# Scoring attention heads in pairs and moving y ahead in the first step of a cross-attention and feed-forward kernel

**Profile.** The page is one execution under the profiler, slowest core; times in us unless marked ns, Lnnn a source line. Parts: engine busy times, 40 slices in busy tenths (PEclk is TensorE's granted clock), DMA queues, the critical chain, the costliest instruction groups (busy, mean ns, idle before and its releaser), DMA issues.

```text
span 1320.8 us, 23522 instructions
## 1 busy us (share of the span) xinstructions
PE 1287.4 (97%) x7705; PEld 1069.4 (81%) x7710; DVE 869.1 (66%) x2462; ACT 575.2 (44%) x1218; POOL 426.4 (32%) x464
## 2 busy tenths in 40 slices
PE   6799999999999999999999999999999999999998
PEld 4589878888888888888888888888888888888898
DVE  5878767676676766776676766767667776753312
ACT  5556445542545425543445534555354543421111
POOL 6779723322223312332123322232122331211111
PEclk8999999999999999999999999999999999999999
DMA  8699889794887859876697957979588875842353
GB/s 334 210 331 296 282 227 213 160 222 136 224 207 174 218 138 237 185 190 167 189 213 174 223 140 200 220 172 202 157 223 198 191 184 165 181 113 101 134 191 130
DMA packets 270888, 259.28 MB, mean 196 GB/s; under 512 B 183088, under 2 KB 213552, under 8 KB 270768
## 3 DMA queue, kind: packets, MB, share of 16 engines
q1 hardware_dynamic: 247888, 236.13, 67.0%
q10 hardware_dynamic: 22880, 21.65, 7.2%
HBM read 149.42 MB, written 20.97 MB: 129 GB/s over the span
## 4 chain that ended last, share of the span: by engine, by line
PE 89%; DVE 3%; POOL 2%; DMA 2%; issue 2%; ACT 1%; SPq 1%; ACTq 1%; DVEq 0%; POOLq 0%
PE gate_ps L1001 25%; PE up_ps L1001 25%; PE down_ps L979 25%; PE pv_ps L927 5%; PE score_ps L895 4%; PE turn_ps L863 2%; POOL dn_lo L1496 1%; DMA raw<-gu_dram 1%; DMA stacks<-gu_lo 1%; SPq L572 1%; ACTq L572 1%; PE pt_ps L908 1%; PE up_ps L979 0%; DVE x_pairs L1231 0%; POOL dn_lo L1486 0%
## 5 line engine op out<-in xcount | busy, mean ns | idle before, releaser
L1477 POOL TENSOR_TENSOR h_lo<-h_full,h_hi 128x512 fp32r<-128x512 f32 (+1 forms) x128 | 157.0, 1226 | 479.1 <-ACT h_hi L1386 479.1
L1309 ACT ACTIVATE probs<-probs,neg_max 128x128 f32<-128x128 f32 x502 | 206.3, 450 | 231.3 <-DVE neg_max L1153 228.7
L1386 ACT ACTIVATE h_hi<-h_full 128x512 fp32r<-128x512 f32 (+1 forms) x144 | 84.1, 584 | 330.5 <-DVE h_full L1215 329.8
L1001 PE MATMUL gate_ps<-yt_hi,gu_hi 128*128 128x512 f32 (+1 forms) x576 | 213.3, 370 | 1.9 <-DVE h_full L1207 1.0
L1001 PE MATMUL up_ps<-yt_hi,gu_hi 128*128 128x512 f32 (+1 forms) x576 | 212.6, 369 | 0.0
L1001 PE MATMUL gate_ps<-yt_lo,gu_hi 128*128 128x512 f32 (+1 forms) x576 | 212.6, 369 | 0.0
L1001 PE MATMUL up_ps<-yt_lo,gu_hi 128*128 128x512 f32 (+1 forms) x576 | 212.3, 369 | 0.0
L1001 PE MATMUL gate_ps<-yt_hi,gu_lo 128*128 128x512 f32 (+1 forms) x552 | 208.6, 378 | 0.0
L1001 PE MATMUL up_ps<-yt_hi,gu_lo 128*128 128x512 f32 (+1 forms) x552 | 207.6, 376 | 0.0
L979 PE MATMUL down_ps<-dn_hi,h_lo 128*128 128x512 f32 x498 | 197.9, 398 | 0.0
L979 PE MATMUL down_ps<-dn_hi,h_hi 128*128 128x512 f32 x498 | 197.1, 396 | 0.7
(11 more groups left out here) (140 smaller groups left out, 1986.5 us busy)
## 6 DMA issues: line engine op xcount, KB each, us to landing
gu_lo<-gu_lo_dram SPq DMA_DIRECT2D x128, 512.0 KB, 4.6
dn_lo<-dn_lo_dram SPq DMA_DIRECT2D x64, 512.0 KB, 4.0
stacks<-split SPq DMA_DIRECT2D x342, 64.0 KB, 2.5
stacks<-split ACTq DMA_DIRECT2D x318, 64.0 KB, 3.2
out_dram<-x_pairs SPq DMA_DIRECT2D x32, 256.0 KB, 4.4
ctx_in<-ctx_dram SPq DMA_DIRECT2D x15, 512.0 KB, 5.2
raw<-gu_dram SPq DMA_DIRECT2D x14, 512.0 KB, 6.0
x_pairs<-gu_dram SPq DMA_DIRECT2D x14, 512.0 KB, 6.8
```

The source lines that it names most:

```text
L1001: mm = pe.matmul((gate_ps, up_ps)[u][:, columns(step)], gu_lo_of(i, a)[:, u, k] if term == 2 else gu_hi[:, a, u, k], (yt_lo if term == 1 e ...
L1309: act.activation(p, p, ACT.Exp, bias=neg_max[:, heads(i, t) % 3, tile:tile + 1], scale=-1.0).then_inc(exp_done, 1)
L1386: act.activation(h_hi[:, j % per, columns(step)], h_full[:, j % 2, columns(step)], ACT.Copy).then_inc(h_hi_done, 1)
L1477: pool.tensor_tensor(h_lo[:, j % per, columns(step)], h_full[:, j % 2, columns(step)], h_hi[:, j % per, columns(step)].bitcast(F32), ALU.s ...
```

**Timings so far.**

| what | value |
|---|---|
| time, median of 3 runs | 1320.67 us (1319.61 to 1322.48) |
| the profiled execution | 1322.59 us, span 1320.8 us |
| TensorE (PE) busy | 1287.4 us, 97% of the span |
| VectorE (DVE) busy | 869.1 us, 66% |
| ScalarE (ACT) busy | 575.2 us, 44% |
| GpSimd (POOL) busy | 426.4 us, 32% |
| granted TensorE clock, mean | 0.993 |
| chain that ended last: PE / DVE / POOL / DMA | 89% / 3% / 2% / 2% |
| TensorE busy in the first 3 of 40 slices (33.0 us each) | 6, 7 and 9 tenths; 9 in nearly all others |

**Task.**

```python
x   = ...   # (16, 256, 512) float32, 16 batches
ctx = ...   # (16, 256, 512) float32: keys and values at once, 16 heads of 32
q = layernorm(x); k = v = ctx
scores = where(k_pos > q_pos, -inf, q @ k.T * 32 ** -0.5)      # causal, per head
x = x + softmax(scores) @ v
y = layernorm(x)
x = x + (silu(y @ w_gate.T) * (y @ w_up.T)) @ w_down.T         # 512 -> 2048 -> 512
```

**Modification.** FIRST scores two heads at a time (pair_scores), two ticks before they are masked, and waits only for the two banks that it writes. The lo part of a fill goes one tick later on VectorE, behind a mask. SECOND's first fill comes at its tick 1 instead of 0; at the seam of the steps VectorE takes the split of probabilities to the next tick's start, and y's turn and split stand at earlier parts. GpSimd makes the second low weight behind y's norm. The first 8 feed-forward products stand in tick 3, the rest 14 a tick from tick 4 as before. load_x_2 stands earlier in SyncE's order, and 18 instead of 14 warm-up matmuls, with 4 more behind the first turn, stand at the start.

```diff
@@
 TICKS = H_PAIR + 6
 MM_TICK = {4: 15, 2: 14}
 OVERLAP = 4
-WARM_FIRST = 14
+LEAD = 8
+WARM_FIRST = 18
+WARM_SCORES = 4
 WARM_TURN = 12
 WARM_PARTS = (0, 2)
 STACK_INC = 16 * 3
@@
                             turned={(31, 0): 0, (33, 0): 1, (36, 0): 2, (36, 1): 3},
                             split={(31, 2): 0, (33, 2): 1, (37, 1): 2, (37, 2): 3})
 SUMS_SECOND = (37, 2)
-TAIL_FIRST = Tail({(33, 1): 1}, {(34, 0): 2, (34, 1): 3}, {(34, 1): 2, (34, 2): 3}, {(34, 2): 2, (35, 0): 3})
+TAIL_FIRST = Tail({(33, 1): 1}, {(33, 2): 2, (34, 0): 3}, {(34, 0): 2, (34, 1): 3}, {(34, 0): 2, (34, 1): 3})
+SUBTRACTED_FIRST = {(34, 1): 2, (34, 2): 3}
 def tail(step):
     return TAIL_FIRST if step is FIRST else TAIL_SECOND if step is SECOND else TAIL
-SECOND_INPUT_STATS = {(6, 2): (1, 0), (7, 1): (1, 1), (18, 2): (2, 0), (19, 2): (2, 1)}
-SECOND_INPUT_MOMENTS = {(7, 2): 1, (20, 2): 2}
-SECOND_INPUT_NORM = {(9, 1): 1, (25, 1): 2}
+SECOND_INPUT_STATS = {(7, 1): (1, 0), (8, 0): (1, 1), (18, 2): (2, 0), (19, 2): (2, 1)}
+SECOND_INPUT_MOMENTS = {(8, 1): 1, (20, 2): 2}
+SECOND_INPUT_NORM = {(10, 0): 1, (25, 1): 2}
 def inputs_of(step):
@@
     def part_of(tiles, n):
         m = MM_TICK[len(tiles)]
+        if tiles == SECOND.fed and n < LEAD:
+            return OVERLAP - 1, 2 * n // LEAD
         start = ticks_of(SECOND)[0] if tiles == SECOND.fed else 0
+        n -= LEAD if tiles == SECOND.fed else 0
         t = min(n // m, TICKS - 1 - start)
         return t + start, min((n - m * t) // (m // 3), 2)
@@
         def fill_at(t, step):
+            if step is SECOND and t < 2:
+                return 1 if t == 1 else None
             if t % 4 == 0 and t in step.heads and t // 4 + 1 <= (3 if step is LAST_HEADS else FILLS):
                 return t // 4 + 1
@@
                     load_x(i, step)
                 if t - 1 in step.heads and not on_pe(step):
                     turn_probs(i, t - 1)
-                if step is SECOND and t == OVERLAP:
-                    load_x_2()
                 if t == 8 and step.batches >= 1:
                     load_batch(i, 1)
                 if step is SECOND and t == 10:
@@
                         sp.wait_ge(w_hi_done[owner], rounded_by(owner))
                 if t >= H_PAIR:
                     attention(1, t - H_PAIR, SECOND)
-            for n in range(2):
-                keep_gu_lo(n)
-                load_gu(n + 2)
+            keep_gu_lo(0)
+            load_gu(2)
+            load_x_2()
+            keep_gu_lo(1)
+            load_gu(3)
             keep_dn_lo(0)
             load_dn(1)
@@
         @block.tensor
         def _(pe):
-            def keep_busy(splits=0):
+            def keep_busy(splits=0, bank=turn_ps):
                 if splits:
                     pe.wait_ge(turn_lo_done, splits)
-                pe.matmul(turn_ps[:], ident[:].bitcast(BF16)[:, 0:P], mask[:].bitcast(BF16), start=True, stop=True)
+                pe.matmul(bank[:], ident[:].bitcast(BF16)[:, 0:P], mask[:].bitcast(BF16), start=True, stop=True)
             def turn_qk(i, g):
@@
                         mm = pe.transpose(turn_ps[:, (2 * n + tile) * P:(2 * n + tile + 1) * P], source, ident[:])
                 mm.then_inc(turned, 1)
-            def group_scores(i, g):
+            def pair_scores(h):
+                i, t = divmod(h, H_PAIR)
+                g = t // 4
                 pe.wait_ge(turn_lo_done, fills(i, g) + 1)
-                if heads(i, 4 * g):
-                    pe.wait_ge(masked, 2 * heads(i, 4 * g))
+                if heads(i, t) >= 4:
+                    pe.wait_ge(masked, 2 * (heads(i, t) - 2))
                 parts = split_into(i, g)
                 for tile in range(2):
                     for n, (q, k) in enumerate(((0, 2), (0, 3), (1, 2))):
-                        for j in range(4):
+                        for j in (t % 4, t % 4 + 1):
                             rows = slice(HD * j, HD * (j + 1))
                             mm = pe.matmul(first_score_ps[j][:, tile * 2 * P:(tile + 1) * 2 * P],
                                            parts[rows, q, tile * P:(tile + 1) * P], parts[rows, k, :],
@@
                 if step is FIRST and tile == step.y_tiles[0]:
                     for n in range(WARM_TURN):
-                        keep_busy(fills(1, 1) + 1)
+                        keep_busy(bank=gate_ps)
                 pe.wait_ge(y_normed, tokens(i, tile) + 1)
                 if step is FIRST and tile == 3:
@@
                     mm.then_inc((gate_done, up_done)[u], 1)
             def at(i, t, part, step):
-                if part == 0 and t in step.heads:
-                    if not direct(i, t // 4):
-                        scores(i, t)
-                    elif t % 4 == 0:
-                        group_scores(i, t // 4)
+                if step is FIRST and (t, part) == (HEADS, 0):
+                    pair_scores(t)
+                if step is FIRST and part == 0 and t % 2 == 0 and t < H_PAIR + OVERLAP - 2:
+                    pair_scores(t + 2)
+                if part == 0 and t in step.heads and not direct(i, t // 4):
+                    scores(i, t)
                 if part == 0 and fill_at(t, step) is not None and not in_pairs(step):
                     turn_qk(i, fill_at(t, step))
                 if part == 1 and on_pe(step):
@@
                         values(i, h, room)
                 if part == 1 and fill_at(t, step) is not None and in_pairs(step):
                     turn_qk(i, fill_at(t, step))
-                if step is FIRST and t < H_PAIR and t % 4 and part in WARM_PARTS:
+                if step is FIRST and t < H_PAIR and t % 4 and part in WARM_PARTS and (t % 4, part) != (1, 0):
                     keep_busy(fills(0, t // 4 + 1) + 1)
-                if step is FIRST and H_PAIR < t < H_PAIR + OVERLAP - 1:
-                    keep_busy(fills(1, 1) + 1)
-                    keep_busy(fills(1, 1) + 1)
+                if step is FIRST and t == H_PAIR + 1:
+                    pe.wait_ge(masked, 2 * heads(1, 0) + 2)
+                    keep_busy(bank=gate_ps)
+                    keep_busy(bank=gate_ps)
                 if tail(step).turned.get((t, part)) in step.y_tiles:
                     turn_y(i, tail(step).turned[t, part], step)
-                if step.fed and (t, part) == (ticks_of(step)[0], 0):
+                if step.fed and (t, part) == (OVERLAP - 1 if step is SECOND else ticks_of(step)[0], 0):
+                    for owner in range(2) if step is SECOND else ():
+                        pe.wait_ge(w_hi_done[owner], rounded_by(owner))
                     pe.wait_ge(y_lo_done, tokens(i - 1, 1 if step is LAST else T_PAIR - 1) + 1)
                 if step.fed:
                     for n in range(len(orders[step.fed])):
@@
                 keep_busy()
             pe.wait_ge(consts_ready, 4)
             turn_qk(0, FIRST.heads[0] // 4)
+            for n in range(WARM_SCORES):
+                keep_busy(bank=down_ps[1])
             run(0, FIRST)
-            for owner in range(2):
-                pe.wait_ge(w_hi_done[owner], rounded_by(owner))
             run(1, SECOND)
             for i in range(2, pairs):
                 run(i, MIDDLE)
@@
                                   ).then_inc(down_free, 1)
             def at(i, t, part, step):
+                if step is SECOND and part == 0 and t < OVERLAP:
+                    for h in turned_at(t - 1, step):
+                        split_probs_lo(i, h)
                 if part == 0 and t in step.heads:
                     mask_scores(i, t, step)
-                if part == (2 if in_pairs(step) else 1) and fill_at(t, step) is not None:
+                if step is FIRST and part == 0 and fill_at(t - 1, step) is not None:
+                    split_qk_lo(i, fill_at(t - 1, step))
+                if step is not FIRST and part == (2 if in_pairs(step) else 1) and fill_at(t, step) is not None:
                     split_qk_lo(i, fill_at(t, step))
-                if part == 2:
+                if part == 2 and not (step is SECOND and t < OVERLAP - 1):
                     for h in turned_at(t, step) if on_pe(step) else [t] if t in step.heads else []:
                         split_probs_lo(i, h)
                 for j in gates_ended(t, part, step):
@@
                     if step is MIDDLE and (kind, a, b) == ("down", groups - 1, 0):
                         split_y_lo(i, T_PAIR - 1, step)
-                tile = y_split_at(t, part, step)
+                tile = SUBTRACTED_FIRST.get((t, part)) if step is FIRST else y_split_at(t, part, step)
                 if tile is not None and not (step is MIDDLE and tile == T_PAIR - 1):
                     split_y_lo(i, tile, step)
                 if step is SECOND and (t, part) == SUMS_SECOND:
@@
             def at(i, t, part, step):
                 if step is FIRST and part == 2:
+                    if (t, 1) in FIRST_INPUT_NORM:
+                        pool.wait_ge(in_normed, 4)
                     for n in pieces_at(t):
```

(2 more changed lines are left out.)

**After the run.** New time over old: 1.0045, so close to no change.

The changed kernel takes 1327.86 us (median of 8 runs, 1324.8 to 1331.08) against 1320.72 us for the kernel before (median of 8, 1319.61 to 1322.79). The ratio is 1.0045, with a 95% interval of 1.0032 to 1.0059: slower, where faster was forecast.

A forecast was written before the change was run, and what follows sets the result against it. The prediction took TensorE, full from about 90 us, as the bound, so only an earlier feed-forward start counts: -2.8 - 0.9 - 1.5 + 0.9 = -4.3 us, giving 1316.4 us, between 1313.0 and 1319.8.

The forecast's parts named there:

- VectorE sets the pace of the first step: In FIRST, VectorE was taken to set the pace, since every head passes through its mask, splits and sums.
- its 3.7 us of waiting for scores: In FIRST, VectorE's wait at three borders between four-head groups; scores two ticks ahead were to remove about 3.5 us.
- 2.8 us of them count: In FIRST, 2.8 of the 3.5 us were counted, as GpSimd must also come forward beyond its 2.1 us wait.
- more warm-ups and a smaller first score: At the start, more warm-up matmuls and a first pair instead of four heads were to save 0.9 us.
- y ahead at the seam of the first two steps: At the seam, y ahead and eight products in tick 3 were to shrink a 2.6 us gap by about 1.5 us.
- 0.9 us for transfers that do not come forward as much: In SECOND's early stretch, 0.9 us of the gain was to be lost, with the DMA share near 1.
- TensorE being full from about 90 us on: From about 90 us TensorE was taken as busy for 10.00 of 10 us, in a part left alone.
- The rival with a chance of 0.05: TensorE's in-order waits at every second head delay the probabilities' turn, about 0.5 us at each of eight pairs: 1323.5 us; slower, 0.05.

**Why the prediction was wrong.**

The forecast was 1316.4 us, from a gain of 4.3 us; the change cost 0.45%.

**Main cause.** Scoring the first step's heads in pairs, two ticks ahead, does not free VectorE; it makes TensorE the engine that the first step waits for. A pair stands in TensorE's order behind a wait for the low part of the next four heads' queries and keys (5.3 us in four waits up to 62 us), and in front of the turn of the probabilities and the values product. TensorE idles in these waits, and behind three of the four the granted clock falls to half. There the pair, the warm-ups, the turn and the product behind it take about twice as long (0.64 us instead of 0.33 for a turn, 0.51 instead of 0.27 for a product): VectorE's wait for values came to 9.1 us, where it was 1.0 before. With the four-head scoring put back, and with it the low part's place on VectorE and a warm-up behind each fill, and with the rest of the change left in, that wait was 0.7 us, y's variance was ready at 53.54 us instead of 58.73, and the kernel took 0.9999 times the time of before instead of 1.0045. With six warm-up matmuls in each of those waits the clock stayed at 1.00 up to 60 us and the variance came at 53.78 us (ratio 1.0024); with the pairs put behind the values product it came at 53.21 us although the clock still fell (1.0014). So the late variance takes both, the order and the clock; of the lost time, each of the two cures gave back only a part.

**Second cause.** The second step's first turn of queries and keys was moved one tick back, so that its low part comes on VectorE behind y's variance, and the nine transfers that follow from it reach SyncE's queue 8.7 us later. They stand in front of the first weight load, which goes out at 66.68 us instead of 58.79, while the DMA engines idle. That move, in the kernel before and with the seam's warm-ups of the changed kernel, measured 1.0017; taken back in the changed kernel it gave 1.0026 instead of 1.0045; taken back on top of the four-head scoring it gave 0.9991 instead of 0.9999, which is within the noise. The two causes are coupled: as the low part stands behind the variance, what makes the variance late makes the weight loads late too. With both taken back the rest of the change measured 0.9991 (0.9982 to 1.0001).

**Point by point.**

- That VectorE sets the pace of the first step, that its 3.7 us of waiting for scores go away nearly whole, and that 2.8 us of them count. The wait fell by 2.5 us, to 1.2 us, but the step that failed is the one behind it: that taking a wait away from the engine that sets the pace leaves the other engines as they were. y's variance came 2.95 us later, not 2.8 earlier.
- That more warm-ups and a smaller first score bring 0.9 us. The second turn of queries and keys does start 0.7 us earlier (12.90 instead of 13.63 us), but the clock is at 0.50 again from 16 to 20 us: the gain was not kept with pairs.
- That y ahead at the seam of the first two steps brings 1.5 us. The mechanism was right and the size was too small: from the variance to the first feed-forward product it took 8.0 us before and 4.25 us after, 3.7 us less. That is why this product starts 0.8 us earlier in a kernel that ends 7 us later.
- That the change is worth what it brings forward the start of the feed-forward, less 0.9 us for transfers that do not come forward as much. This premise failed too. It rested on TensorE being full from about 90 us on; before the change it was busy for 10.00 of 10 us from 90 to 110 us, but for 7.94 from 140 to 150 us. In the eight traces (the kernel before, the changed one and six variants of the two) the third step's first product comes 106.2 to 108.7 us behind the start of weight 2's low part, whatever was changed, but 111.0 to 119.5 us behind the first feed-forward product; and in each of them TensorE waits in front of it, for 0.9 to 2.5 us, for a low weight that is loaded back. This speaks for a second step that is paced by the making of the low weights: load, GpSimd, store; no run moved that work alone. With four-head scoring the feed-forward started 6.0 us earlier than before the change, the low part started at 68.04 us as before (68.07), and the time was the same. The 0.9 us for transfers stood for bandwidth, after a DMA share near 1; what held the loads back was the order on SyncE's queue, with a DMA share of 0.00 from 50 to 60 us, and the first of them went out 7.9 us later.
- The rival with a chance of 0.05, that TensorE's waits in order for masks and fills hold back the turn of the probabilities, is what happened. It was priced at 0.5 us at each of eight pairs, with no fall of the clock, and ended at 1323.5 us; eight times 0.5 us is 4.0 us, which about cancels the gain of 4.3, and the way from there to 1323.5 us is not worked out. The clock of 0.51 was read in the kernel before, from 10 to 20 us, but it was not added to the rival, nor did it raise its chance.

The Trainium skill, TensorE: Matmul & The Clock Gate, section "What's actually happening" of Part 1, says that the throttled clock is the default and that activity releases it. These traces agree in the main: TensorE stood idle for about half of 44 to 46 us and was granted 0.50 from 46 to 52 us, and with matmuls that compute nothing in such waits it was granted 1.00 from 10 to 60 us. Not every wait was followed by a fall, though: behind the one that ended at 36.20 us the clock stayed at 1.00.

**What stays open.** The kernels with warm-ups in the waits and with the pairs moved back have landmarks within 1.5 us of those with four-head scoring in their profiled executions, and still measured 1.0024 and 1.0014 against 0.9999. The executions in these traces took nearly the same time (1323.32, 1322.37 and 1323.43 us): the first two lie 1.0 to 1.2 us below the median of their kernels, the third 1.5 us above. So the traces agree because the executions do, and where the other executions spend the 1.4 to 2.5 us between the medians no trace shows. To issue the weight loads ahead of the stack transfers was not tried.

**What to carry to other kernels.**

Before a wait of the pacing engine is taken away by putting work ahead on another in-order engine, add up what that engine must then do in front of the pacing engine's next operand, at the clock that it will have after the new waits. And find what the stage behind really follows: here an earlier start of the products, by 6.0 us, was worth nothing, and the spacing in the traces points to the low weights, behind a queue of small transfers, as what set the pace. A transfer that is moved later can move what stands behind it on its queue: here nine of them came 8.7 us later, and the load behind them 7.9 us.

**What was not expected of the hardware.**

Idle stretches of TensorE of 1.1 to 1.7 us were followed by some 3 to 7 us at half clock (from the shares missing in the windows of 2 us), in some places and not in others: after the wait of 1.09 us up to 44.94 us the clock fell to 0.50, after one of 1.10 us up to 36.20 us it stayed at 1.00. Why the one and not the other, no run shows. And nine small transfers of 64 KB each took SyncE 5.8 to 7.2 us to issue, about 0.7 us each, and the load behind them on the queue was issued only after them.
